# An eight-core graph and expert kernel: x split two blocks at a time, and one bias product per group for the first two groups

## The diff under test

Scaling, rounding and subtraction of x are done for two blocks at a time in every piece, and TensorE and the loads wait per pair of blocks. For groups 0 and 1 the bias matmul in front of each expert product is dropped. Instead the normalised weights of a group are written three times (columns 0, 32 and 64 on), turned by one transpose, split into hi and lo, and multiplied once with a matrix that holds the hi, lo and hi parts of b_exp in the same rows; VectorE adds the result to x1. Groups 2 and 3 keep their bias matmuls. The buffers `rows` and `b_in` are put into others, and the selector rows are made earlier.

```diff
+PART_ROWS = (0, 32, 64)
...
-ROWS_AT = 18
+ROWS_AT = -1
+TURN_WEIGHTS_AT = 33
+WEIGHT_HIGH_AT = 34
+WEIGHT_LOW_AT = 37
+BIAS_AT = 46
+ADD_BIAS_AT = 45
...
-        rows = sb("rows", [P, PAIRS, P])
+        rows = agg_sum[:, :, :].rearrange("p g d -> p (g d)").rearrange("p (q i) -> p q i", i=P)
...
-        def chunks_to_free(end):
-
-            return min(n for n in range(X_CHUNKS + 1) if FIRST_UNIT[n] >= end - X_RING)
+        def pairs_to_free(end):
+
+            return max(0, -(-(end - X_RING) // ROW_PAIR))
...
+                    sp.wait_ge(bias_zeroed, 1)
+                    for row in PART_ROWS:
+                        sp.dma_start(bias_in[row:row + E, :], b_exp.rearrange("q (i d) -> (q i) d", i=PAIR)
+                                     ).then_inc(bias_landed, 16)
...
+            nc.gpsimd.memset(bias_in[:, :], 0.0).then_inc(bias_zeroed, 1)
+            nc.gpsimd.memset(weight_n[:, :, :], 0.0).then_inc(weights_zeroed, 1)
...
+                    low_rows = slice(PART_ROWS[1], PART_ROWS[1] + E)
+                    part = bias_parts[low_rows, :]
+                    pool.wait_ge(bias_hi_ready, 1)
+                    nc.gpsimd.tensor_tensor(part, bias_in[low_rows, :], part.bitcast(F32), ALU.subtract
+                                            ).then_inc(bias_parts_ready, 1)
+                    pool.wait_ge(bias_parts_ready, 1)
...
-                for j in range(b.start, b.stop):
-                    c, row = divmod(j - b.start, ROW_PAIR)
-                    part = x_chunk(k)[:, c, row, :]
-                    nc.scalar.activation(part, part, ACT.Copy, scale=rstd0[:, j:j + 1]).then_inc(x_scaled, 1)
-                act.wait_ge(x_scaled, b.stop)
-                nc.scalar.activation(x_rows(xn_hi, k), x_chunk(k), ACT.Copy).then_inc(xn_hi_ready, 1)
+                for c in range(row_pairs_of(k).start, row_pairs_of(k).stop):
+                    for row in range(ROW_PAIR):
+                        j = c * ROW_PAIR + row
+                        part = x_pair(c)[:, row, :]
+                        nc.scalar.activation(part, part, ACT.Copy, scale=rstd0[:, j:j + 1]).then_inc(x_scaled, 1)
+                    act.wait_ge(x_scaled, (c + 1) * ROW_PAIR)
+                    nc.scalar.activation(x_rows(xn_hi, c), x_pair(c), ACT.Copy).then_inc(xn_hi_ready, 1)
...
+                act.wait_ge(bias_landed, 16 * len(PART_ROWS))
+                nc.scalar.activation(bias_parts[:, :], bias_in[:, :], ACT.Copy).then_inc(bias_hi_ready, 1)
...
+            def weight_high():
+                act.wait_ge(weight_turned_once, SHARED)
+                nc.scalar.activation(weight_turned[:, :, :], weight_out, ACT.Copy).then_inc(weight_hi_ready, 1)
...
-                dve.wait_ge(xn_hi_ready, k + 1)
-                nc.vector.tensor_tensor(x_rows(xn_lo, k), x_chunk(k), x_rows(xn_hi, k).bitcast(F32), ALU.subtract
-                                        ).then_inc(xn_lo_ready, 1)
+                for c in range(row_pairs_of(k).start, row_pairs_of(k).stop):
+                    dve.wait_ge(xn_hi_ready, c + 1)
+                    nc.vector.tensor_tensor(x_rows(xn_lo, c), x_pair(c), x_rows(xn_hi, c).bitcast(F32), ALU.subtract
+                                            ).then_inc(xn_lo_ready, 1)
...
+                    copies = weight_n[:, g, 0:32 * len(PART_ROWS)].rearrange("p (c i) -> p c i", i=32)[:, :, 0:E]
+                    nc.vector.tensor_scalar(copies, weight[:, g, :].unsqueeze(1).to_broadcast([P, len(PART_ROWS), E]),
+                                            wsum[:, 2, g:g + 1], None, ALU.mult).then_inc(weights_ready, 1)
+
+            def weight_low():
+                dve.wait_ge(weight_hi_ready, 1)
+                low_rows = slice(PART_ROWS[2], PART_ROWS[2] + E)
+                part = weight_turned[low_rows, :, :]
+                nc.vector.tensor_tensor(part, weight_out[low_rows, :, :], part.bitcast(F32), ALU.subtract
+                                        ).then_inc(weight_lo_ready, 1)
+
+            def add_biases():
+
+                dve.wait_ge(bias_out_ready, SHARED)
+                dve.wait_ge(combined, PAIR * SHARED * (PAIRS - 1))
+                for g in range(SHARED):
+                    nc.vector.tensor_tensor(x1[:, g, :], bias_out[:, g, :], x1[:, g, :], ALU.add).then_inc(bias_added, 1)
...
             def turn(b):
                 pe.wait_ge(xn2_ready, groups_of(b).stop)
+                if b == 1:
+                    pe.wait_ge(bias_added, SHARED)
...
+            def turn_weights():
+
+                pe.wait_ge(weights_ready, SHARED)
+                for g in range(SHARED):
+                    nc.tensor.transpose(weight_out[:, g, :], weight_n[:, g, :], ident[:, :]).then_inc(weight_turned_once, 1)
+
+            def biases():
+                pe.wait_ge(weight_lo_ready, 1)
+                pe.wait_ge(bias_parts_ready, 1)
+                for g in range(SHARED):
+                    nc.tensor.matmul(bias_out[:, g, :], weight_turned[:, g, :], bias_parts[:, :], start=True, stop=True
+                                     ).then_inc(bias_out_ready, 1)
...
-                nc.tensor.matmul(o, b_rows[:, q, :], b_parts[:, first:first + at.stop - at.start], start=True, stop=False)
+                with_bias = g >= SHARED
+                if with_bias:
+                    nc.tensor.matmul(o, b_rows[:, q, :], b_parts[:, first:first + at.stop - at.start], start=True, stop=False)
...
-                    pe.wait_ge(xn_lo_ready, s + 1)
                     for b in range(blocks):
+                        if b % ROW_PAIR == 0:
+                            pe.wait_ge(xn_lo_ready, (first + b) // ROW_PAIR + 1)
                         for i, g in enumerate(groups):
                             tile(s, first + b, b * len(groups) + i, g)
```

More of the change, by code:

```diff
@@ L157, in build_program @@
         unused = mask_scaled[:, 0:G * D].rearrange("p (g d) -> p g d", d=D)
-        b_in = sb("b_in", [P, PAIR * D])
         b_parts = sb("b_parts", [P, PAIR * D], F32R)
-        rows = sb("rows", [P, PAIRS, P])
+        bias_in = sb("bias_in", [P, D])
+        bias_parts = sb("bias_parts", [P, D], F32R)
         b_rows = sb("b_rows", [P, PAIRS, P], F32R)
@@ L189, in build_program @@
         xn2 = sb("xn2", [P, SHARED, D])
+        b_in = xn2[:, :, :].rearrange("p g d -> p (g d)")
         x2_hi = sb("x2_hi", [P, SHARED, D], F32R)
@@ L204, in build_program @@
         wsum = sb("wsum", [P, 3, G])
-        weight_n = sb("weight_n", [P, G, E])
+        weight_n = sb("weight_n", [P, G, P])
+        weight_turned = sb("weight_turned", [P, SHARED, P], F32R)
         bank = [ctx.enter_context(nc.psum_tensor(f"bank{k}", [P, 512], F32)) for k in range(8)]
@@ L220, in build_program @@
         inv_spread = bank[1][:, P:2 * P]
+        weight_out = bank[1][:, 2 * P:(2 + SHARED) * P].rearrange("p (g i) -> p g i", i=P)
+        bias_out = bank[7][:, :].rearrange("p (g d) -> p g d", d=D)
         x_landed = [sem(f"x_landed{k}") for k in range(X_CHUNKS)]
@@ L260, in build_program @@
         b_parts_ready = sem("b_parts_ready")
+        bias_zeroed = sem("bias_zeroed")
+        bias_landed = sem("bias_landed")
+        bias_hi_ready = sem("bias_hi_ready")
+        bias_parts_ready = sem("bias_parts_ready")
+        weights_zeroed = sem("weights_zeroed")
+        weight_turned_once = sem("weight_turned_once")
+        weight_hi_ready = sem("weight_hi_ready")
+        weight_lo_ready = sem("weight_lo_ready")
+        bias_out_ready = sem("bias_out_ready")
+        bias_added = sem("bias_added")
         count_ready = sem("count_ready")
@@ L308, in x_place, with x_pair, x_rows @@
             return slice(first % X_RING * D, (first % X_RING + blocks) * D)
-        def chunks_to_free(end):
-            return min(n for n in range(X_CHUNKS + 1) if FIRST_UNIT[n] >= end - X_RING)
[L314 to L318, removed]
+        def pairs_to_free(end):
+            return max(0, -(-(end - X_RING) // ROW_PAIR))
+        def x_pair(c):
+            first = c * ROW_PAIR % X_RING * D
+            return x_in[:, first:first + ROW_PAIR * D].rearrange("p (d t) -> p t d", t=ROW_PAIR)
+        def x_rows(t, c):
+            return t[:, c * ROW_PAIR:(c + 1) * ROW_PAIR, 0:D]
         def x_landing(k):
@@ L366, in load_x @@
             def load_x(k):
-                over = chunks_to_free(FIRST_UNIT[k + 1])
+                over = pairs_to_free(FIRST_UNIT[k + 1])
                 if over:
@@ L391, in _ @@
                     q = i - W_FROM
-                    sp.wait_ge(xn_lo_ready, chunks_to_free(J + (q + 1) * STEP // D))
+                    sp.wait_ge(xn_lo_ready, pairs_to_free(J + (q + 1) * STEP // D))
                     sp.dma_start(w_place(q), w_exp[q]).then_inc(w_landed[q], 16)
@@ L485, in scale_x @@
             def scale_x(k):
-                b = blocks_of(k)
                 act.wait_ge(dev0_step, dev_steps(k + 1))
-                for j in range(b.start, b.stop):
-                    c, row = divmod(j - b.start, ROW_PAIR)
```

(32 more changed lines are left out.)

## What the kernel has to compute

```python
def gnn(cur, inc):
    mask = inc > 0
    head = mask / max(sqrt(sum(mask * mask, -1)), 1e-12)
    inc = inc + head
    return (inc @ cur) / sum(inc, -1)

def ffn(x):
    logits = softmax(x @ W_gate + b_gate)
    thresholds = sigmoid(x @ W_thr + b_thr) * 0.25
    adapted = logits - thresholds
    weights = adapted * (adapted >= 0)
    weights = weights / where(sum(weights) == 0, 1, sum(weights))
    ex_out = einsum('td,edf->etf', x, W_exp) + b_exp[:, None, :]
    return einsum('etf,te->tf', ex_out, weights)

x = x + gnn(layernorm(x), adj)
x = x + ffn(layernorm(x))
```

## Baseline

| | us |
|---|---|
| time, median of 3 runs | 116.92 (116.49 to 118.59) |
| the profiled execution's own time | 117.61 |
| its span, slowest core (core 0) | 116.1, granted clock 0.983 |
| its span, the other cores | 114.3 to 114.9, granted clock 0.994 to 1.000 |
| TensorE busy, core 0 | 107.6 (93%) |
| VectorE busy | 88.8 (76%) |
| ScalarE busy | 59.5 (51%) |
| GpSimd busy | 31.2 (27%) |
| TensorE waits for xn_lo, core 0 | 3.2, three times, the longest 2.1 |
| VectorE idle before the third joint combination (L815) | 1.6 |
| VectorE idle before the second normalising (L749) | 1.3 |

### Its profile

How to read it: one execution, slowest core, us unless ns; L and a number is a source line. 1 busy time by engine, 2 the same in 40 slices (tenths; PEclk the granted TensorE clock), 3 DMA queues, 4 the chain that set the end, 5 groups by cost and what they waited for, 6 DMA issues and landing times.

```text
span 116.1 us, 2405 instructions; the slowest of 8 cores (114.3 to 116.1 us)
## 1 busy us (share of the span) xinstructions
PE 107.6 (93%) x771; PEld 97.7 (84%) x771; DVE 88.8 (76%) x163; ACT 59.5 (51%) x115; POOL 31.2 (27%) x51
## 2 busy tenths in 40 slices
PE   3979899939999999999999999999999999999980
PEld 1328999929999999999999998888898899787870
DVE  1469999989994788593897998599985570757882
ACT  4259996899949995738997306500430011111100
POOL 5245555643733283003065000008100200200000
PEclk9999999996799999999999999999999999999999
DMA  1999999676999999997000000000000002000101
GB/s 36 265 261 277 329 340 349 199 246 200 224 339 299 311 325 305 335 353 264 23 0 6 0 0 3 0 6 0 3 0 0 0 0 96 0 0 3 45 0 45
DMA packets 6061, 15.92 MB, mean 137 GB/s; under 512 B 1048, under 2 KB 1560, under 8 KB 6048
## 3 DMA queue, kind: packets, MB, share of 16 engines
q1 hardware_dynamic: 6048, 15.76, 43.8%
HBM read 15.23 MB, written 0.52 MB: 136 GB/s over the span
## 4 chain that ended last, share of the span: by engine, by line
PE 67%; DMA 12%; DVE 6%; issue 5%; ACT 5%; SPq 2%; DVEq 0%; ACTq 0%
PE bank L983 13%; DMA adj_in<-adj_shared 12%; PE bank L921 11%; PE bank L923 11%; PE bank L922 11%; PE bank L925 8%; PE bank L926 8%; ACT x_in L492 2%; PE bank L980 2%; DVE xn_lo L640 2%; ACT xn_hi L494 2%; SPq L370 1%; DVE odd_sums L837 1%; DVE x L856 1%; PE bank L954 1%
## 5 line engine op out<-in xcount | busy, mean ns | idle before, releaser
L921 PE MATMUL bank<-xn_hi,adj_hi 128*128 128x258 f32 x128 | 37.4, 292 | 3.2 <-DVE xn_lo L640 3.2
L923 PE MATMUL bank<-xn_hi,adj_lo 128*128 128x258 f32 x128 | 36.5, 285 | 0.0
L922 PE MATMUL bank<-xn_lo,adj_hi 128*128 128x256 f32 x128 | 36.4, 284 | 0.0
L921 PEld LDWEIGHTS bank<-xn_hi,adj_hi 128*128 128x128 f32 x128 | 24.6, 193 | 4.6 <-issue 4.1
L925 PE MATMUL bank<-xn_hi,mask 128*128 128x258 f32 x96 | 27.6, 287 | 0.0
L926 PE MATMUL bank<-xn_lo,mask 128*128 128x256 f32 x96 | 27.5, 286 | 0.0
L922 PEld LDWEIGHTS bank<-xn_lo,adj_hi 128*128 128x128 f32 x128 | 24.6, 192 | 0.3
L923 PEld LDWEIGHTS bank<-xn_hi,adj_lo 128*128 128x128 f32 x128 | 24.6, 192 | 0.0
L483 ACT ACTIVATE adj_hi<-adj_in 128x1024 fp32r<-128x1024 f32 (+1 forms) x19 | 17.4, 918 | 12.8 <-DMA adj_in<-adj_shared 5.5
L654 DVE TENSOR_TENSOR adj_lo<-adj_in,adj_hi 128x1024 fp32r<-128x1024 f32 (+1 forms) x19 | 21.1, 1110 | 2.2 <-ACT adj_hi L483 1.7
L926 PEld LDWEIGHTS bank<-xn_lo,mask 128*128 128x128 f32 x96 | 18.6, 194 | 0.0
(11 more groups left out here) (87 smaller groups left out, 133.1 us busy)
## 6 DMA issues: line engine op xcount, KB each, us to landing
adj_in<-adj_late SPq DMA_DIRECT2D x8, 512.0 KB, 11.2
x_in<-x_all SPq DMA_DIRECT2D x5, 512.0 KB, 6.4
adj_in<-adj_shared SPq DMA_DIRECT2D x5, 512.0 KB, 7.4
x_in<-w_exp SPq DMA_DIRECT2D x4, 512.0 KB, 12.1
x_in<-x_all SPq DMA_DIRECT2D x6, 256.0 KB, 5.7
adj_in<-adj_shared SPq DMA_DIRECT2D x6, 256.0 KB, 7.0
x<-x_own SPq DMA_DIRECT2D x1, 512.0 KB, 9.5
out<-x SPq DMA_DIRECT2D x4, 128.0 KB, 2.0
```

Of the source, the lines that this page charges most:

```text
L921: nc.tensor.matmul(agg[g][:, 0:DX], a_hi, x_hi, start=start, stop=False)
L922: nc.tensor.matmul(agg[g][:, 0:D], a_hi, x_lo, start=False, stop=False)
L923: mm = nc.tensor.matmul(agg[g][:, 0:DX], a_lo, x_hi, start=False, stop=stop)
```

## Timing with the edit

Faster: a run takes 0.61% less time than it did.

| | before | after |
|---|---|---|
| time, median of 14 runs each, us | 117.19 (116.49 to 118.80) | 116.38 (115.94 to 117.15) |
| ratio, with 95% interval | | 0.9939 (0.9913 to 0.9966) |
| the profiled execution's own time, us | 117.61 | 117.15 |
| its span by core, us | 114.3 to 116.1 | 112.4 to 115.6 |
| VectorE busy, slowest core, us | 88.8 | 89.5 |

The change gained 0.6%, about 0.7 us. The forecast was 2.5 us. Medians are over all runs; a ratio leaves out the slow runs, those that took over 1.5% more than the fastest of their kernel or that had one half of the chip slower at a lower clock.

What follows compares the result with a forecast made beforehand. The prediction took TensorE, busy for 93% of the span, to bound the kernel. Its sum was 116.9 - 1.4 (bias products) - 1.0 (start) - 0.1 (clock) = 114.4 us, 8 times in 10 between 113.6 and 115.6 us.

Steps and rivals of the forecast that it cites:

- The stall: ScalarE, with selector rows moved ahead, stands for GpSimd 1 to 2 us near 44 us; adjacency split about 5 us ahead.
- The start: First four-block piece of x: with two blocks the first pair is ready about 1.9 us sooner, counted as 1.0 us gain.
- The clock term: Perhaps 0.2 us more where a long TensorE wait was followed by half clock (core 0); 0.1 us in the sum.
- The bias products: Groups 0 and 1: eight products, together 1.84 us, become two transposes (0.22 us) and two products (0.23 us), saving about 1.4 us.
- The chain of waits: After the first quarter the chain stays on TensorE up to the last 9 us, so work taken there moves the end.
- VectorE's two new additions and the low part: VectorE gets 0.85 us for additions, 0.4 us for turned weights' low part; mostly fit in free 1.6 and 1.3 us.

## Review

### Why the prediction was wrong

**The main cause.** The forecast was 114.4 us, with a gain of 2.5 us; measured were 116.38 us, a gain of 0.7 us. The missing part is mostly a new stretch of 1.4 us ahead of the spread matmul. The selector rows (which pick a bias row for the bias matmuls of groups 2 and 3) are made at tick -1 (before: 18), so ScalarE stands for GpSimd ahead of its splits; and with x in pairs ScalarE and VectorE have more operations to do there. Both make VectorE's two subtractions for `w_lo` (the low part of the expert weights) late, by 0.5 to 4.1 us by core, and they fall together with GpSimd's two inverse-norm operations. These take 2.71 us instead of 0.94 us, and TensorE, which had no wait there before, stands 0.6 to 1.7 us, by core, for the sign count and the spread.

How much of this the early selectors cost is bounded by runs in which only their place was changed. With one bias product per group and x in whole pieces, moving them back to tick 0 took the kernel from 116.48 us (12 runs) to 115.57 us (4 runs) on the same chip, and no core waited for the count or the spread any more. With x in pairs as well, and the selectors at tick 0, the kernel took 0.985 (0.977 to 0.992) and, on another chip, 0.980 (0.974 to 0.985) of the time before, against 0.994 (0.991 to 0.997) for the change as made, which was not timed beside them; the stretch ahead of the spread fell from 38.59 us to 37.67 us in one profile and to 38.27 us in the other, so 0.3 to 0.9 of the 1.4 us went with them.

**The stall was seen and not followed.** The prediction said that ScalarE would stand 1 to 2 us for the selectors, and that this cost nothing, since the adjacency split was 5 us ahead of TensorE. ScalarE stood 0.8 to 1.2 us, and TensorE never waited for the split, though little was left: in core 6 the split ended 5.0 us ahead of its first use before (45.01 and 50.02 us) and 2.4 us after (47.84 and 50.20 us), and VectorE's low part of it only 1.0 us ahead. The failed step is that the prediction stopped at that one reader and put the stall at nothing. Behind the split VectorE has `w_lo`, which had ended 0.3 us ahead of GpSimd's operations, and ScalarE has the counts, which in the median core came 0.3 us late. Together that is 0.3 us from ScalarE and 1.8 us from GpSimd, 2.1 us at the degrees (27.83 us after the first four-block piece starts instead of 25.78 us); about 0.6 us of it was slack, and 1.4 us reached TensorE.

**The lateness adds up, its price does not.** Counted from the start of the first four-block piece, the median core starts `w_lo` at 21.98 us in the kernel before, 1.0 us later with x in pairs alone, 1.7 us later with the one bias product and the early selectors alone, 0.0 us later with that product and the selectors at tick 0, and 2.8 us later with all of it. The stretch up to the spread, however, grew by 0.39 us, 0.37 us, nothing and 1.43 us. By itself each part's lateness was mostly taken up by the gap ahead of GpSimd and the slack ahead of the spread; together they left less of either. The prediction looked at VectorE's and ScalarE's work for the pairs only as a gain at the start, and that work is over a third of this lateness: five more roundings on ScalarE (two of 0.68 us for one of 1.15 us) and five more subtractions on VectorE (two of 0.69 us for one of 1.22 us).

**The start, forecast at 1.0 us, gave 0.7 us.** The prediction took the first pair to be ready 1.9 us sooner, as the sum of three shorter operations in series, and counted 1.0 us of it. But in most cores VectorE does not follow ScalarE at once. In core 6 after the change the rounded pair is there at 23.29 us (22.61 + 0.68), and VectorE subtracts at 25.27 us, behind the statistics of the piece after the next:

```profile
24.07 1.27 DVE L682 BATCH_NORM_STATS2 stats<-x_in 128x6 f32<-128x512 f32 x2
25.27 1.27 DVE L687 TENSOR_TENSOR xn_lo<-x_in,xn_hi 128x512 fp32r<-128x512 f32 x2
26.08 0.36 PE L994 MATMUL bank<-xn_hi,adj_hi 128*128 128x258 f32 x1 [0.91 <-DVE xn_lo L687]
```

VectorE's order set that start before the change as well (core 6 before):

```profile
23.54 1.27 DVE L636 BATCH_NORM_STATS2 stats<-x_in 128x6 f32<-128x512 f32 x2
24.74 1.20 DVE L640 TENSOR_TENSOR xn_lo<-x_in,xn_hi 128x1024 fp32r<-128x1024 f32 x1
26.09 0.36 PE L921 MATMUL bank<-xn_hi,adj_hi 128*128 128x258 f32 x1 [1.45 <-DVE xn_lo L640]
```

What is gained is the second half of one subtraction, 0.5 us (TensorE's wait for the piece falls from 1.45 to 0.91 us in the median core), not the shorter way on ScalarE. In core 6 even that does not show in the start, as VectorE's statistics came 0.5 us later; by core the start moved from 1.6 us sooner to 0.9 us later, so 0.7 us is a median of one profile each, and that it came near the 1.0 us is partly luck. The chain that was read for the forecast was that of core 0, whose VectorE stood 0.42 us for ScalarE there; in core 1 it was 0.1 us and in the other six nothing. With the pairs alone the kernel took 0.993 (0.990 to 0.997) of the time before.

**The clock term is open.** The forecast held 0.1 us for a clock that falls less. In the profiles core 0's granted clock was 0.983 before, and no core's was below 0.994 after. Over the timed runs a core below 0.99 stood in 17 of 40 runs of the kernel before and in 2 of 14 of the changed kernel. The forecast had this sign; what it is worth in the median time was not measured.

**The bias products were right.** The forecast dropped eight bias products of 0.23 us and put two transposes and two products in their place, a gain of 1.4 us; measured were 1.6 us from the spread to the last matmul (47.40 to 45.78 us), of which the last 0.2 us are not explained. (The chain of waits of core 0 before left TensorE at 103.8 us, 12 us before the end and not 9 us as the prediction read it; the dropped products lie ahead of that.) The two transposes took 0.22 us and the two products 0.24 us. VectorE's two new additions and the low part took 0.76 and 0.42 us and fitted. With the product alone and the selectors at tick 0 the kernel took 0.981 (0.973 to 0.989) of the time before, with 45.70 us in that stretch.

**The collision.** Two more subtractions of the same shape between the two of `w_lo`, in the kernel before, slowed GpSimd in all 8 cores (2.29 us for the pair) and made TensorE wait 0.6 to 0.8 us where it had not. That shows the mechanism; the time rose by only 0.1% (-0.2% to +0.5%), so its price is read from the traces (the stretch up to the spread grew by 0.84 us) and not from the time of this run. The Trainium skill, "SBUF — State Buffer", section "Who interferes with whom", states that a VectorE instruction with two SBUF inputs contends with a GpSimd instruction that reads SBUF. The trace agrees: `w_lo` reads two SBUF operands, and in core 6 of the changed kernel the first GpSimd operation ends at 52.19 us (50.95 + 1.24), just behind the first subtraction's end near 52.1 us (50.89 + 1.22).

**What stays open.** With x in pairs and the selectors at tick 0, some cores still wait for the spread, 0.5 to 1.1 us in seven cores of one profile; there `w_lo` still starts 1.3 and 1.8 us later than in the kernel before (two profiles), where the pairs alone make it 1.0 us. What the early selectors cost in time with x in pairs was not measured side by side. A kernel with `w_lo` placed behind the inverse norms was not tried.

### What to carry to other kernels

When an instruction moves ahead on an in-order engine, follow every instruction behind it to its readers, not only the one with the nearest deadline: here the deadline, 5 us away before, was still met, and the loss came two engines further on. Add up the lateness of all parts of a change at each such point before it is held against the slack there: two parts that cost 0.4 us each alone cost 1.4 us together. A short chain on GpSimd that gates much work should keep clear of VectorE's long operations with two inputs in SBUF; look for rows where VectorE ends just before GpSimd starts. And where pieces are made smaller to start sooner, read on an ordinary core whether the reader was waiting for the piece at all, or was busy with something else.

### What the runs showed of the hardware

GpSimd's two tiny operations (128x2) take 0.23 and 0.71 us by themselves, and 1.24 and 1.47 us when VectorE's subtractions of 128x1024 run (the first in six cores of the changed kernel, the second in all eight); the subtractions stay at 1.22 us each. So the lateness falls on GpSimd alone. The first operation, started 0.06 us behind a subtraction, ended with it; but later in core 6 one of 128x1 took 2.16 us, from 77.82 to 79.98 us, beside two VectorE operations of 128x1024 back to back (77.54 to 79.89 us), so the price is not limited to the one operation that it meets first. GpSimd's low part of `b_parts` (4x512) took 1.41 us before and 2.00 us after in core 6; with x in pairs alone it took 2.0 us too in every core, and with x in whole pieces and the one bias product 1.4 us in 15 of the 16 cores of two kernels.
